# An RWKV layer on one core: full transposes and halved first LoRA matmuls, weights loaded in two groups, and orders of their own for the first two sequences

## What was changed

Six things change. The attention sum is transposed by 8 full 128x128 transposes, not by 64 32x32 matmuls in two phases, and so the score matmuls and `vp` put a channel tile, not a quarter of the tokens, on each group of 32 partitions; a small leading matmul of each score step goes. The first LoRA matmul is done per half of the tokens (128 columns) into two column groups, and the matmul and mix after it follow. The counts of products are kept by one semaphore per step. The weights are loaded as wk, wv, (state, second x), wr, wg, and after the first swap DMAs wo, fr, fk, fv. Reloads of x are issued ahead of `prime`. The order lists are changed, and the second pass has its own.

```diff
 tensor=dict(
     first="""
-        warm2 f_norm warm4 f_lora0 warm8 f_lora1 f_m20 f_dec1 warm6 f_m21 f_dec2 f_m22 f_k0 f_k1 f_m23 f_v0
-        f_v1 f_k2 f_k3 f_m24 f_v2 f_r0 f_v3 f_r1 f_r2 f_r3 warm14""".split(),
+        f_norm warm4 warm2 warm6 f_lora0 f_lora1 f_m20 warm14 f_dec1 f_m21 f_dec2 f_m22 f_k0 f_k1 f_m23 f_k2
+        f_k3 f_v0 f_m24 f_v1 f_v2 f_v3 f_r0 f_r1 f_r2 f_r3 warm8""".split(),
+    second="""
+        b_g0 b_score0 b_g1 b_g2 f_norm b_score1 b_score2 b_score3 b_score4 b_g3 b_vtok f_lora0 f_lora1
+        b_ktok f_m20 b_kv0 b_kv1 f_dec1 f_m21 f_dec2 b_acc f_k0 f_m22 b_apply0 b_apply1 f_k1 f_k2 f_v0 f_k3
+        b_gn0 b_gn1 f_v1 f_m23 b_wo0 f_m24 b_wo1 f_v2 f_v3 f_r0 b_norm20 b_norm21 f_r1 f_r2 f_r3""".split(),
     main="""
         c_fk b_score0 c_fr0 b_score1 b_g0 c_fr1 b_score2 c_fv0 c_fv1 b_score3 b_g1 f_norm b_score4 b_g2 b_g3
-        b_vtok f_lora0 f_lora1 b_ktok f_m20 b_kv0 f_m21 b_kv1 f_m22 f_dec1 f_dec2 b_acc f_k0 f_k1 b_apply0
-        b_apply1 f_k2 f_k3 f_v0 f_v1 b_gn0 b_gn1 f_m23 b_wo0 f_m24 f_v2 f_v3 b_wo1 b_norm20 f_r0 f_r1
+        b_vtok f_lora0 f_lora1 b_ktok f_m20 b_kv0 b_kv1 f_m21 f_dec1 f_m22 f_dec2 b_acc f_k0 f_k1 b_apply0
+        b_apply1 f_k2 f_k3 f_v0 f_v1 b_gn0 b_gn1 f_m23 b_wo0 f_m24 b_wo1 f_r0 f_v2 f_v3 f_r1 b_norm20
         b_norm21 f_r2 f_r3""".split(),
...
 gpsimd=dict(
...
+    second="""
+        f_stats b_prod0 b_prod1 b_prod2 b_prod3 b_prod4 b_add1 f_sx b_add2 b_add3 b_add4 b_s0 f_mix1 f_mix2
+        f_mix3 b_wo0 b_wo1 f_mix4""".split(),
...
         # the weights
+        load_big(("wk", wk), ("wv", wv))
+        sp.dma_start(s0_s[:], s0).then_inc(w_loaded["s0"], 16)
         load_x(1, 1)
-        sp.dma_start(s0_s[:], s0).then_inc(w_loaded["s0"], 16)
-        for n, src in (("wk", wk), ("wv", wv), ("wr", wr), ("wg", wg), ("wo", wo), ("fr", fr), ("fk", fk),
-                       ("fv", fv)):
-            sp.dma_start(big[n][:], src).then_inc(w_loaded[n], 16)
+        load_big(("wr", wr), ("wg", wg))
...
         turn(0)
+        load_big(("wo", wo), ("fr", fr), ("fk", fk), ("fv", fv))
         prime(0)
...
         # prime: the copy vp of v
-        for j in range(NG):
+        for c in range(C):
             for g in range(NG):
-                sp.dma_start(to[32 * j:32 * j + 32, g], v[32 * g:32 * g + 32, :, Q * j:Q * j + Q]
+                sp.dma_start(vp[32 * c:32 * c + 32, g * L:(g + 1) * L], vT[32 * g:32 * g + 32, c * L:(c + 1) * L]
                              ).then_inc(s_["vp_ready"], 16)
...
         with sp.Fori(0, PAIRS - 1) as j:
             turn(2 * j + 2)
+            reload(2 * j + 3, 1)
             prime(2 * j + 2)
-            reload(2 * j + 3, 1)
             store(2 * j + 1)
...
         # f_lora
-                    for c in range(2 if i == 0 else 1):
-                        to, lhs = ((slice(32 * c, 32 * c + 32), w1_s[:, q, P:P + LORA]) if i == 0 else
-                                   (slice(0, P), w1_s[:, q, 0:P]))
-                        ins = nc.tensor.matmul(FB[to, at:at + L], lhs, xmix[:, 2, q, :], start=(q == 0),
-                                               stop=(q == C - 1), skip_group_check=True)
+                    if i == 0:
+                        for t in range(T):
+                            ins = nc.tensor.matmul(FB[LORA * t:LORA * t + LORA, 0:P], w1_s[:, q, P:P + LORA],
+                                                   xmix[:, 2, q, t * P:t * P + P], start=(q == 0),
+                                                   stop=(q == C - 1), skip_group_check=True)
+                    else:
+                        ins = nc.tensor.matmul(FB[:, at:at + L], w1_s[:, q, 0:P], xmix[:, 2, q, :], start=(q == 0),
+                                               stop=(q == C - 1))
...
         # f_m2, j == 0
+                    for c in range(C):
+                        for t in range(T):
+                            rows, to = slice(LORA * t, LORA * t + LORA), t * E + c * P
+                            ins = nc.tensor.matmul(FA[:, to:to + P], w2w_s[rows, c * P:c * P + P], thA[rows, :],
+                                                   start=True, stop=True)
...
         # b_score
-                nc.tensor.matmul(groups[0:64, 0, 0:16], hm_s[0:32, 0:64], pp[0:32, i % 2, 0:16], start=True, stop=True)
-                    w = {0: Q, 1: Q // 2, 2: Q, 4: 2 * Q, 8: 2 * Q}[m]
-                    moving = pp[:, i % 2, at:at + C * NG * w].rearrange("p (c j w) -> p c j w", c=C, j=NG)
-                    at += C * NG * w
-                    for j in range(NG):
+                    w = {0: L, 1: L // 2, 2: L, 4: 2 * L, 8: 2 * L}[m]
+                    for c in range(C):
                         for g in range(NG):
                             rows = slice(32 * g, 32 * g + 32)
-                            ins = nc.tensor.matmul(groups[32 * j:32 * j + 32, g, to:to + C * w], hm_s[rows, rows],
-                                                   moving[rows, :, j, :], start=True, stop=True)
+                            ins = nc.tensor.matmul(groups[32 * c:32 * c + 32, g, to:to + w], hm_s[rows, rows],
+                                                   pp[rows, i % 2, at:at + w], start=True, stop=True)
+                        at += w
...
         # b_acc
-            for phase in range(2):
-                if phase == 1:
-                    pe.wait_ge(s_["accA_ready"], b + 1)
-                for c in range(C):
-                    for two in range(2):
-                        for j in (0, 2, 1, 3):
-                            t, rows, to = j // 2, slice(32 * j, 32 * j + 32), slice(Q * (j % 2), Q * (j % 2) + Q)
-                            r = (t + phase) % 2
-                            at = attended(r, t, c) + 32 * two
-                            ins = nc.tensor.matmul(BA[to, at:at + 32], a[rows, 2 * r + two, c, :], ident_s[rows, rows],
-                                                   start=(phase == 0 and c == 0 and two == 0), stop=False,
-                                                   skip_group_check=True)
-                ins.then_inc(s_["accA_ready" if phase == 0 else "accT_ready"], 1)
+            for t in range(T):
+                for g in range(NG):
+                    at = attended(g // RG, t, 0)
+                    to = BA[:, at:at + C * WS].rearrange("p (c x) -> p c x", c=C)[:, :, 32 * (g % RG):32 * (g % RG) + 32]
+                    ins = nc.tensor.matmul(to, acc[:, g * L + t * P:g * L + t * P + P], eye, start=(t == 0 and g % RG == 0),
+                                           stop=False, is_transpose=True, skip_group_check=True)
+            ins.then_inc(s_["accT_ready"], 1)
```

More of the change, by code:

```diff
@@ L64 @@
         first="""
-            f_stats f_norm f_xin f_centre f_mix0 f_mix1 f_mix2 f_mix3 f_mix4""".split(),
+            f_stats f_norm f_xin f_mix0 f_mix1 f_mix2 f_centre f_mix3 f_mix4""".split(),
+        second="""
+            f_stats b_step1 b_mul0 f_norm f_mix1 b_step2 b_mul1 b_step4 b_red1 b_mul2 f_mix2 b_red2 b_mul3
+            b_red3 b_mul4 f_xin b_gate0 b_gate1 b_step8 b_red4 f_mix0 f_mix3 b_kv b_scan b_exp b_var0 b_var1
+            b_root b_nrm0 b_nrm1 b_gn b_wo0 b_xhat20 f_mix4 b_wo1 b_xhat21 b_norm2""".split(),
         main="""
@@ L75 @@
         first="""
-            f_mix1 f_stats f_mix2 f_sx f_mix3 f_mix4""".split(),
+            f_mix1 f_mix2 f_sx f_mix3 f_mix4 f_stats""".split(),
+        second="""
+            f_stats b_prod0 b_prod1 b_prod2 b_prod3 b_prod4 b_add1 f_sx b_add2 b_add3 b_add4 b_s0 f_mix1 f_mix2
+            f_mix3 b_wo0 b_wo1 f_mix4""".split(),
         main="""
-            b_prod0 f_stats b_prod1 b_prod2 b_prod3 b_prod4 b_add1 b_add2 b_add3 f_sx b_add4 b_s0 f_mix1 f_mix2
+            b_prod0 f_stats b_prod1 b_prod2 b_prod3 b_prod4 b_add1 b_add2 b_add3 b_s0 f_sx b_add4 f_mix1 f_mix2
             f_mix3 b_wo0 f_mix4 b_wo1""".split(),
         last="""
-            b_prod0 b_prod1 b_prod2 b_prod3 b_s0 b_prod4 b_add1 b_add2 b_add3 b_add4 b_wo0 b_wo1""".split()),
+            b_prod0 b_prod1 b_prod2 b_prod3 b_prod4 b_add1 b_add2 b_add3 b_add4 b_s0 b_wo0 b_wo1""".split()),
     scalar=dict(
         first="""
-            f_norm f_lora0 f_lora1 f_dec1 f_mix1 f_dec2 f_k0 f_k1 f_v0 f_v1 f_r0 f_r1 f_mix2 f_mix3 f_mix4""".split(),
+            f_mix1 f_norm f_mix2 f_lora0 f_lora1 f_dec1 f_dec2 f_k0 f_k1 f_v0 f_v1 f_mix3 f_r0 f_mix4 f_r1""".split(),
+        second="""
+            f_norm b_g0 b_rcopy b_g1 b_vtok f_lora0 f_lora1 b_ktok b_kv0 b_kv1 f_mix1 f_dec1 b_decays f_dec2
+            b_exp f_mix2 b_sq0 b_sq1 f_k0 b_gn f_mix3 f_mix4 f_v0 f_k1 f_v1 b_norm2 f_r0 f_r1""".split(),
         main="""
-            c_fk0 c_fr0 b_rcopy c_fr1 c_fk1 b_g0 f_norm b_g1 b_vtok f_lora0 f_lora1 b_ktok b_decays b_kv0 f_mix1
-            b_kv1 f_dec1 f_dec2 b_exp f_mix2 f_k0 b_sq0 b_sq1 b_gn f_mix3 f_v0 f_k1 f_mix4 f_v1 b_norm2 f_r0
+            c_fr0 c_fk0 b_rcopy c_fr1 c_fk1 b_g0 f_norm b_g1 b_vtok f_lora0 f_lora1 b_ktok b_kv0 f_mix1 f_dec1
```

(108 more changed lines are left out.)

17 lines of the change are left out of this document (9 added, 8 removed).

## The computation

```python
# x: (8, 256, 512), state from ctx_2048: (8, 18, 512); H = 32 heads of S = 16; all float32
xn  = ln(x, ln1_w, ln1_b)
sx  = token_shift(xn, state[:, 1])                 # previous row minus this row
xxx = tanh((xn + sx * maa_x) @ maa_w1)             # 5 groups of 32 columns
xxx = matmul(xxx, maa_w2)                          # 5 mixes of 512
x5  = xn[:, :, None] + sx[:, :, None] * (maa_stack + xxx)
w   = exp(-exp(time_decay + tanh(x5[1] @ decay_w1) @ decay_w2))
r, k, v = x5[3] @ Wr.T, x5[0] @ Wk.T, x5[2] @ Wv.T
g   = silu(x5[4] @ Wg.T)
for t in range(256):                               # per head, s is 16 x 16
    a = k_t[:, None] * v_t[None, :]
    out_t = r_t @ (u * a + s)
    s = a + w_t[:, None] * s
att = groupnorm_per_head(out) * gn_w + gn_b
x   = x + att * g @ Wo.T
xn2 = ln(x, ln2_w, ln2_b); sx2 = token_shift(xn2, state[:, 0])
rr  = sigmoid((xn2 + sx2 * ffn_maa_r) @ ffn_Wr.T)
kk  = square(relu((xn2 + sx2 * ffn_maa_k) @ ffn_Wk.T))
x   = x + rr * (kk @ ffn_Wv.T)
```

## The kernel as it stood

| what | value |
|---|---|
| time, median of 3 | 858.51 us |
| profiled execution | 861.73 us, span 859.7 us |
| TensorE matmul busy | 748.1 us, 87% of the span |
| TensorE weight load busy | 521.3 us, 61% |
| VectorE busy | 510.2 us, 59% |
| GpSimd busy | 364.0 us, 42% |
| ScalarE busy | 320.1 us, 37% |
| chain that ended last, by engine | PE 46%, DVE 17%, issue 12%, SPq 7%, POOL 6%, ACT 6%, DMA 5% |
| mean granted TensorE clock | 0.943 |

### Its profile

One profiled execution on the slowest core, in us unless ns is written; L12 is line 12 of the kernel. 1 busy time (PEld: TensorE's weight loads), 2 busy tenths in 40 slices (PEclk: granted clock), 3 DMA queues, 4 the chain that ended last, 5 costly groups with the idle time before them and its releaser, 6 DMA issues.

```text
span 859.7 us, 20141 instructions
## 1 busy us (share of the span) xinstructions
PE 748.1 (87%) x8616; PEld 521.3 (61%) x8616; DVE 510.2 (59%) x782; ACT 320.1 (37%) x602; POOL 364.0 (42%) x208
## 2 busy tenths in 40 slices
PE   4597789998899977999799987999799987999777
PEld 3476466846666566756667466655667566645743
DVE  2444773587637963479546873469546873466541
ACT  1011283317432482315632273414732273415211
POOL 1004734573355632664444732565354732573000
PEclk9788799999899997999899998999999998999979
DMA  6701000201001000100002000110002000100000
GB/s 192 324 1 26 1 9 2 50 2 32 3 14 37 25 8 2 30 23 31 3 4 47 26 8 2 24 28 29 6 2 48 26 8 2 21 5 26 3 0 25
DMA packets 29443, 24.81 MB, mean 29 GB/s; under 512 B 22129, under 2 KB 23985, under 8 KB 28337
## 3 DMA queue, kind: packets, MB, share of 16 engines
q1 hardware_dynamic: 29360, 23.54, 9.6%
HBM read 14.09 MB, written 4.19 MB: 21 GB/s over the span
## 4 chain that ended last, share of the span: by engine, by line
PE 46%; DVE 17%; issue 12%; SPq 7%; POOL 6%; ACT 6%; DMA 5%; DVEq 0%; POOLq 0%; ACTq 0%
PE FB L487 15%; SPq L323 7%; PE BAB L699 5%; POOL pp L421 5%; DVE half L1144 4%; PE FB L524 4%; PE BAB L677 3%; PE FA L547 3%; PE FA L738 3%; DMA xt<-x 3%; DVE half L1160 2%; PE BAB L657 2%; DMA thR<-thB 2%; PE FB L495 2%; DVE kT L1074 1%
## 5 line engine op out<-in xcount | busy, mean ns | idle before, releaser
L390 POOL TENSOR_TENSOR xmix<-xmix,sx 128x1024 f32<-128x1024 f32 x28 | 67.6, 2415 | 182.4 <-ACT xmix L839 182.4
L421 POOL TENSOR_TENSOR pp<-rT,kT 128x2048 f32<-128x2048 f32 (+1 forms) x32 | 108.6, 3403 | 36.2 <-DVE rT L1079 35.7
L487 PE MATMUL FB<-xmix,wk_s 128*128 128x256 f32 x256 | 70.1, 435 | 2.8 <-issue 2.8
L437 POOL TENSOR_TENSOR acc<-acc,half 128x512 f32<-128x512 f32 x32 | 45.3, 1416 | 57.0 <-DVE half L1160 54.7
L411 POOL TENSOR_TENSOR pp<-half,kT 128x1024 f32<-128x1024 f32 x8 | 21.3, 2658 | 112.8 <-ACT rT L827 112.8
L392 POOL TENSOR_TENSOR xmix<-xmix,xnT 128x1024 f32<-128x1024 f32 x28 | 66.4, 2371 | 2.2
L1160 DVE TENSOR_REDUCE half<-half 128x256 f32<-128x2048 f32 (+2 forms) x32 | 64.5, 2016 | 0.6
L487 PE MATMUL FB<-xmix,wg_s 128*128 128x256 f32 x256 | 64.3, 401 | 0.0
L487 PEld LDWEIGHTS FB<-xmix,wk_s 128*128 128x128 f32 x256 | 55.5, 221 | 13.4 <-issue 4.0
L738 PE MATMUL FA<-fv_s,vexp 128*128 128x512 f32 x128 | 60.2, 614 | 2.9 <-ACT vexp L946 2.8
L717 PE MATMUL FA<-vexp,fk_s 128*128 128x256 f32 x256 | 59.6, 393 | 3.4 <-DVE vexp L1290 3.4
(11 more groups left out here) (124 smaller groups left out, 1367.2 us busy)
## 6 DMA issues: line engine op xcount, KB each, us to landing
xt<-x SPq DMA_DIRECT2D x8, 512.0 KB, 3.7
vp<-vT SPq DMA_DIRECT2D x128, 32.0 KB, 1.9
out<-vexp SPq DMA_DIRECT2D x8, 512.0 KB, 2.8
wk_s<-wk SPq DMA_DIRECT2D x1, 1024.0 KB, 8.1
wv_s<-wv SPq DMA_DIRECT2D x1, 1024.0 KB, 10.1
wr_s<-wr SPq DMA_DIRECT2D x1, 1024.0 KB, 12.1
wg_s<-wg SPq DMA_DIRECT2D x1, 1024.0 KB, 14.1
wo_s<-wo SPq DMA_DIRECT2D x1, 1024.0 KB, 16.0
```

What stands on the lines that cost most here:

```text
L390: nc.gpsimd.tensor_tensor(slot, slot, sx[:], ALU.mult).then_inc(s_["mixm_ready"], 1)
L421: ins = nc.gpsimd.tensor_tensor(pp[:, i % 2, 0:size].rearrange("p (n i j) -> p n i j", i=m, j=m), spread(r.unsqueeze(3), 3, m), spread(k.u ...
L437: nc.gpsimd.tensor_tensor(a, a, added(i).rearrange("p (n m) -> p n m", m=m), ALU.add).then_inc(s_["acc_ready"], 1)
L487: ins = nc.tensor.matmul(dst[:, c * L:(c + 1) * L], weight[:, q, c * P:(c + 1) * P], src[:, q, :], start=(q == 0), stop=(q == C - 1))
```

## On the chip

Change in run time: -3.3%.

The changed kernel takes 831.7 us (median of four, 828.23 to 833.73), against 858.49 us for the kernel before. The ratio is 0.9665 with a 95% interval of 0.9636 to 0.9695: about 29 us faster.

A forecast was written before the change was run, and what follows sets the result against it. TensorE was taken to bound the steady part (busy 91.91 of 100 us) and the tanh-half swap DMA the start. 16 + 12 + 4 = 32 us off 858.5 gives 826 us, range 812 to 843.

The forecast's parts named there:

- four terms: Steady TensorE work 16 us, start 12 us, second pass 4 us, x reload 0 to 1 us.
- the narrow work: Steady part: less TensorE time for attention sum, first LoRA matmul and score matmuls, 2.8 us per sequence, taken as 16 us.
- the reload: x reload ahead of the copy of v: helps VectorE, said not to be the bound, 0 to 1 us.
- the start: Start-up: 4 MB fewer ahead of the tanh-half swap, which then lands soon after its issue, 12 us off the chain.
- the second pass: Second pass: token shift moved ahead of three sums, gate work for TensorE during the products, 4 us gained.
- the discount: Steady part: 22 us in eight sequences cut to 16, as the shorter sum lies just ahead of the wait for states.
- the transposes: Attention sum: 2.3 us per sequence replaced by eight full transposes at 1.0 us, 1.3 us less.
- the LoRA matmul: First LoRA matmul: 1.9 us per sequence, streams half the columns afterwards, 0.95 us less.
- the leading matmuls: Small leading score matmuls: 1.6 us busy in a window of 1.2 sequences, half counted, 0.6 us less.
- the opposite: Copy of v 4 us late per sequence behind the x reload, about 862 us; slower by over 0.5% given 0.03.
- the 350 assumed: Start-up DMA rate of about 350 GB/s, by which 4 MB fewer ahead of the swap save 11 to 12 us.

## Looking back

### Why the prediction was right in the total and wrong in its parts

The total was right: forecast 826 us, in 812 to 843, measured 831.7. Of its four terms one was about right, one too large, one had the wrong sign and one was nearly left out. That they add up is luck in part: against the forecast the runs give about 3 us more for the narrow work, 7 us more for the reload, 3.5 us less for the start and 12 us less for the second pass.

**Main cause of the outcome: less TensorE work, and x loaded in time to use it.** With the narrow TensorE work alone (full transposes of the sum, halved first LoRA matmul, no leading score matmuls), in the old order and with the old loads, the kernel took 842.1 us against 861.3, 19 us less. With the reload of x moved ahead of the copy of v besides, and nothing else, it took 833.9 against 860.1, 26 us less, and its steady period of 93.61 us equals the 93.53 us of the whole change (97.65 before). The counterproof: the whole change with only the reloads put back behind the copy of v took 858.0 us against 860.1. The two other measured parts, the new load order (8.5 us gained) and the list of the second pass (about 8 us lost), nearly cancel.

**The narrow work, taken at 16 us: right in size, with the discount in the wrong place.** Alone it gave 19 us, in 14 to 24. The sizes per sequence were 1.2 us for the transposes (taken as 1.3), 0.9 for the LoRA matmul (0.95) and 1.4 of busy time for the leading matmuls (0.6 counted, half of their busy time). Counting half was right: with the leading matmuls put back into the kernel after, the stage from the first FFN matmul to the token shift took 0.65 us longer in every steady period (33.3 against 32.6), and the time rose by 4.7 us. The discount was put at the wait ahead of the apply steps, but in the part of the period that holds that wait TensorE idled as long as before (8.2 us). The time was swallowed between the first FFN matmul and the token shift, in the score stage: with the narrow work alone, and x still late, that stage took 33.9 us as against 34.0 before, though 1.4 us of leading matmuls were gone from it, and TensorE's idle time over five periods rose from 44.1 to 49.2 us. After the whole change it is 46.2 us.

**The x reload, taken at 0 to 1 us: the step that failed most.** It was said to help VectorE, "which is not the bound". But VectorE's list runs in order: the statistics of the next x stand ahead of the first multiply of the scores, and x was issued behind 16 DMAs of 0.6 us each. This could be read before the change: in the kernel before, VectorE waited for x in six sequences, 21.8 us in all, and on the page of that kernel the chain that ended last gave 7% to SyncE's issuing of the copy of v and 3% to the load of x. With the narrow work alone VectorE waited 3.5 us for x in the period looked at, and TensorE waited 1.5 us behind it, 0.8 of them for an activation to which the chain leads from the load of x. Moving the reload took 1.3 us off the score stage of every period; by the ratios (0.9777 - 0.9699 = 0.0078) it is worth 6.7 us with the old lists, give or take 7, and 27 us with the new ones, where x came later still: there VectorE waited 7.8 us, TensorE 4.05 us in one piece, and its clock fell to half behind it. The forecast feared the opposite, that the copy of v would be late behind the reload; the reload was on its way (at 429.09 us in one period) 4.8 us ahead of the end of v's copy, because the output projection it waits for is finished before that copy.

**The start, taken at 12 us: right in mechanism, somewhat too large.** With all eight weights ahead of the swap of the tanh halves the kernel took 839.4 us against 861.3, 8.5 us more than with two groups by the ratios, and the swap took 20.43 us and not 10.58. The trace shows 10.0 us at the first r. The term was mis-sized at the rate: 4 MB cost 9.9 us of waiting (20.43 - 10.58), which is 426 GB/s and not the 350 assumed, and the trace before had shown 377 between 20 and 40 us. And the swap did not land soon after its issue, since four weights still stood before it; the tanh copy came 4.9 us earlier than before (19.26 against 24.16 us), but with one group of loads the swap landed at 40.64 us all the same, where it had landed at 40.38. The Trainium skill, page "DMA: Bandwidth & Descriptors", section "Queues, rings and completion order", says that each DMA engine takes the descriptors of one ring in their order; by that rule a 64 KB copy waits for the megabytes issued ahead of it, and the trace agrees with 10.58 and 20.43 us.

**The second pass, taken as a gain of 4 us: the wrong sign.** With the second pass on the main order the kernel took 825.1 us against 861.3, 7.9 us less than with its own order list by the ratios, in 2 to 14, and 3.7 us less between the profiled executions. The forecast was that the token shift comes ahead of the sums and that TensorE gets gate work during the products. The token shift did come 4.0 us earlier (88.20 against 92.22 us), moved ahead of two sums and not three, since the main order has it ahead of the last one already. The gate work brought no less idle time: from the first r to the LoRA matmuls TensorE idled 12.9 us with either order. The LoRA matmuls came 1.6 us forward (94.96 against 96.56 us), and from there to the first FFN matmul the kernel needed 62.5 us and not 56.9. What failed is that a lead at the token shift was taken for a lead of the pass. In the new list the third mix matmul (`f_m22`) stands behind the first k projection, so it cannot fill the gap in which that projection waits 3.74 us for GpSimd's mix, and the granted clock, 0.50 from 110 to 120 us against 0.97, had fallen to half even before that wait. 3.6 of the 5.6 us are TensorE's busy time for the same matmuls, 2.0 are idle time.

The four measured parts, 19 + 7 + 8.5 - 8 = 27 us, nearly make up the 29 us. What remains, the new neighbours in the other lists, is within the intervals; the equal steady periods say that they bring next to nothing there.

### What to carry to other kernels

- Where every engine runs a fixed list, ask of each DMA what stands behind it in the list of the engine that waits. A load issued behind 16 small copies held up an engine that was 59% busy, and through it TensorE.
- A time taken out of the busiest engine is only paid if what it waits for next comes earlier too; so a cut and a move that are each worth 7 to 19 us can hang together, and one edit (the reload) can cancel the whole.
- A step moved forward pays only if the engine has work up to its next late input. Here 4.0 us at the token shift became 1.6 us at the LoRA matmuls and 4.0 us of delay at the FFN, most of it because more work ran at half the clock.
- Split a period where the edit acts. The score stage repeats within 0.1 us in the kernel after and shows 0.65 us plainly; the whole period, in which the granted clock varies, would have said 1.6 us.

### What the runs showed of the hardware

- TensorE's granted clock fell from 1.00 (2.4 GHz) to 0.50 (1.2 GHz) behind waits. With the reloads late it was 1.00 ahead of a wait of 4.05 us and 0.50 behind it, and eight gate matmuls took 3.78 us instead of 1.97. With the second pass on the main order it fell about 1 us behind a wait of 2.84 us, and the next sixteen k matmuls took 5.21 us. In the kernel after it had fallen by 109 us, behind waits of 1.06 and 1.83 us with 2 us of work between them, before the wait of 3.74 us began. Waits of 1.32 and 0.93 us with 1 us of work between them (second pass on the main order, 108 to 112 us) left the k projection at full rate: sixteen matmuls in 3.69 us.
- SyncE's issue of a copy from SBUF to SBUF of 32 KB took about 0.6 us with rows of 256 bytes (median 0.602) and with rows of 1 KB (0.591): a quarter of the packets did not make it cheaper, nor did it land much earlier (1.9 and 1.8 us).
- GpSimd's mix at 109.34 us took 4.05 us where the shortest takes 2.17; VectorE's scan (108.06 to 111.41 us), with two inputs in SBUF, ran beside it. The Trainium skill, page "SBUF — State Buffer", section "SBUF: two separate sides", names one port pair that VectorE with two SBUF inputs and GpSimd hold one at a time. By that rule the mix waits for the scan's end; it ended at 113.39 us, 1.98 us after the scan. With the second pass on the main order the same mix (108.78 us, 2.97 us) began beside another VectorE operation with two inputs and ended 2.02 us after that one, and the scan, begun at 109.75 us, ended 2.15 us after the mix. All this agrees with the rule, but no run took the scan away, so it is not shown.
